# The last wide rows of a graph layer, split by result bank instead of by row

**Profile.** One profiled execution on the slowest core, in us unless ns is written; L12 is line 12 of the kernel. 1 busy time (PEld: TensorE's weight loads), 2 busy tenths in 40 slices (PEclk: granted clock), 3 DMA queues, 4 the chain that ended last, 5 costly groups with the idle time before them and its releaser, 6 DMA issues.

```text
span 244.4 us, 2432 instructions
## 1 busy us (share of the span) xinstructions
PE 209.6 (86%) x1086; PEld 87.2 (36%) x1086; DVE 41.6 (17%) x102; ACT 15.1 (6%) x34; POOL 6.1 (2%) x17
## 2 busy tenths in 40 slices
PE   0268999697869987999999898969999689997995
PEld 0143344242323532353334243414444224332354
DVE  1752033304400200023000530202100000000052
ACT  2130011101200110010000300000000000000000
POOL 6000020000000000000010000000000000000000
PEclk9999999999979997989999999979999979999999
DMA  8999999999999999999999999999999999999996
GB/s 321 429 429 429 429 428 415 430 429 442 426 429 429 436 425 429 429 429 411 410 456 422 447 431 441 415 415 463 434 415 415 456 429 400 429 429 412 416 395 268
DMA packets 6127, 102.79 MB, mean 421 GB/s; under 512 B 1266, under 2 KB 1854, under 8 KB 3046
## 3 DMA queue, kind: packets, MB, share of 16 engines
q1 hardware_dynamic: 5584, 102.37, 98.2%
q10 hardware_dynamic: 374, 0.12, 0.2%
q0 software_dynamic: 160, 0.16, 0.2%
HBM read 101.37 MB, written 1.28 MB: 420 GB/s over the span
## 4 chain that ended last, share of the span: by engine, by line
DMA 57%; PE 40%; SPq 1%; DVE 0%; issue 0%
DMA raw<-adj_group 57%; PE acc L631 33%; PE turned L631 4%; PE acc L646 1%; PE y L591 1%; PE y L596 1%; SPq L272 1%; PE y L659 0%; PE y L661 0%; SPq L263 0%; PE turned L579 0%; DVE out_sb L540 0%; SPq L268 0%; PE acc L677 0%; DVE sums L523 0%
## 5 line engine op out<-in xcount | busy, mean ns | idle before, releaser
L631 PE MATMUL acc<-raw,g_sb 128*64 128x512 f32 (+1 forms) x780 | 168.1, 579 | 20.1 <-DMA raw<-adj_group 20.1
L631 PEld LDWEIGHTS acc<-raw,g_sb 128*64 128x64 f32 x780 | 56.5, 142 | 112.3 <-issue 80.0
L631 PE MATMUL turned<-raw,g_sb 128*64 128x196 f32 x156 | 18.5, 342 | 0.1
L631 PEld LDWEIGHTS turned<-raw,g_sb 128*64 128x64 f32 x156 | 11.6, 140 | 15.9 <-issue 14.9
L448 DVE TENSOR_TENSOR out_sb<-y,bias 128x128 f32<-128x128 f32 x20 | 4.4, 283 | 55.0 <-ACT g_sb L363 55.0
L506 DVE TENSOR_TENSOR sums<-acc,rnn_bc 128x512 f32<-128x512 f32 x4 | 2.7, 688 | 63.3 <-PE acc L631 61.3
L591 PE MATMUL y<-w_both,ht 128*128 128x256 f32 (+1 forms) x40 | 12.1, 441 | 0.8 <-ACT ht L357 0.8
L591 PEld LDWEIGHTS y<-w_both,ht 128*128 128x128 f32 x40 | 8.0, 217 | 3.9 <-issue 2.7
L532 DVE TENSOR_TENSOR out_sb<-y,out_sb 128x512 f32<-128x512 f32 (+1 forms) x5 | 3.2, 636 | 25.8 <-PE y L659 21.9
L579 PE MATMUL turned<-ident,h_pairs 128*128 128x128 f32 x20 | 3.7, 315 | 4.0 <-DVE h_pairs L436 4.0
L424 DVE TENSOR_REDUCE var<-sums 128x8 f32<-128x512 f32 x5 | 3.4, 686 | 21.5 <-ACT sums L338 21.5
(11 more groups left out here) (60 smaller groups left out, 46.0 us busy)
## 6 DMA issues: line engine op xcount, KB each, us to landing
raw<-adj_group SPq DMA_DIRECT2D x9, 5120.0 KB, 27.0
raw<-adj_group SPq DMA_DIRECT2D x6, 4880.0 KB, 23.2
raw<-adj_group SPq DMA_DIRECT2D x4, 2048.0 KB, 20.6
raw<-adj_group SPq DMA_DIRECT2D x1, 4096.0 KB, 23.9
raw<-adj_group SPq DMA_DIRECT2D x1, 3840.0 KB, 22.8
raw<-adj_group SPq DMA_DIRECT2D x2, 1024.0 KB, 22.2
raw<-adj_group SPq DMA_DIRECT2D x4, 392.0 KB, 22.6
x_sb<-x SPq DMA_DIRECT2D x2, 576.0 KB, 4.4
```

The costliest lines, as they stand in the source:

```text
L631: last = nc.tensor.matmul(acc[b][s * HALF:(s + 1) * HALF, 0:width], g_sb[:, t, :], k, start=t == 0, stop=t == CH - 1, tile_position=(0, s ...
```

**Old kernel.**

| what | before |
|---|---|
| median of 3 runs | 246.09 us |
| the profiled execution, and its span | 245.87 us, 244.4 us |
| mean granted TensorE clock | 0.965 |
| TensorE busy with matmuls | 209.6 us (86%) |
| VectorE busy | 41.6 us (17%) |
| DMA | 102.79 MB, mean 421 GB/s |
| chain that ended last | DMA 57%, PE 40% |
| load of the matrix, issue to landing (most forms) | 20.6 to 27.0 us |
| store of the banks' results, 1152 KB | issued at 238.92 us, 4.5 us to landing |
| store of the last 392 nodes | issued at 242.64 us |

**Task.**

```python
h = jnp.maximum(_layernorm(x, axis=-1), 0.0)
neighbors = adj_matrix @ h
neighbors = neighbors / (num_neighbors[:, None] + EPS)
self_and_neighbor = jnp.concatenate([h, neighbors], axis=-1)
out = self_and_neighbor @ fc_w.T + fc_b
return x + jax.nn.relu(out)
```

**Modification.** The third group ends two rows earlier, at row 35. Rows 36 to 38 come as 1024-column parts: those of bank 3 in two loads (36 and 37, then 38), those of bank 4 in three loads of one row. Rows 28 to 31 of the third group are one load instead of two. The turning of bank 3 stands behind row 36 of bank 4's part, that of bank 4 behind row 38 of it, ahead of all narrow rows. `finish(3)` stands ahead of `scale(4)` in VectorE's queue.

```diff
-ROWS_READ = [(0, 39), (0, 24), (24, 38), (38, 39), (38, 39), (24, 39)]
+ROWS_READ = [(0, 39), (0, 24), (24, 36), (36, 39), (36, 39), (24, 39)]
...
 LESS = (4, 4, 4, 4, 4, 4, 4, 2, 2, 1)
-STEPS = [ALL, ALL, LESS, LESS, LESS, LESS]
-RING = [(12, 0), (12, 4), (15, 11), (32, 2), (32, 3), (82, 3)]
+ONE = (1, 1, 1, 1, 1, 1, 1, 1, 1, 1)
+TWO = (4, 4, 4, 4, 4, 4, 4, 4, 2, 2)
+STEPS = [ALL, ALL, TWO, TWO, ONE, LESS]
+RING = [(12, 0), (12, 4), (15, 11), (32, 0), (32, 3), (82, 3)]
...
-    FLIP_AFTER = {(1, 6): 0, (1, 8): 1, (1, 10): 2, (4, 38): 3, (5, 27): 4}
+    FLIP_AFTER = {(1, 6): 0, (1, 8): 1, (1, 10): 2, (4, 36): 3, (4, 38): 4}
...
-                if g in (0, G - 2):
-                    for b in COMPLETE[0] if g == 0 else (*COMPLETE[3], *COMPLETE[4]):
-                        finish(b)
+                for b in COMPLETE.get(g, ()):
+                    finish(b)
             scale_last(G - 1)
             finish_last()
```

**Forecast.** TensorE was taken to bound the end: late merged load to 235.1, first turning 235.75, stall and second turning 237.2, narrow rows 242.8 instead of 241.42. The sum of 1.4 us, taken as 1.2, gave 247.3 us, between 246.6 and 247.8.

**Effect.** Run time went up by 0.75%.

The changed kernel took 247.61 us (median of 11 runs, 247.21 to 249.02), the kernel before 246.21 us beside it (11 runs, 245.93 to 246.52). The ratio is 1.0075, with a 95% interval of 1.0062 to 1.0088: 1.8 us slower. The means, 248.09 and 246.24 us, are as far apart; the medians lie closer, at 1.4 us. The executions of the changed kernel lie on two levels with nothing between them: six from 247.21 to 247.61 us, mean 247.37, and five from 248.82 to 249.02 us, mean 248.95. The kernel before has one level. The execution recorded of the changed kernel is of the upper one (249.0 us).

The account below looks back on a forecast made before the run.

Parts of the forecast that it names:

- the end is TensorE's, not the DMA's: End of the kernel: TensorE bounds it by a narrow margin, hardly pausing from 225.77 until 241.42, the DMA already through.
- the second bank's turning: Before the narrow rows: it can't start until that bank's scaling ends, so TensorE idles 0.8 us, then turns for 0.65 us: 237.2.
- rows 28 to 31, as one load: Third group: the four rows land near 216.2; TensorE, done with the group's first four rows at 213.47, stands until then.
- this late start: Wide rows after the merged load's landing near 216.2: TensorE reaches 235.1, where it got to 234.57 before.
- From there it has 64 matmuls of whole rows and 24 of the bank parts, 88 at 0.215 us, 18.9 us: to 235.1: TensorE's wide matmuls from the merged load's landing near 216.2, with all later loads landing ahead of it.
- the terms added up to 1.4: Whole kernel: narrow rows end at 242.8 instead of 241.42, the tail behind unchanged, so the sum is 1.4 us.
- the 0.2 taken off: Whole kernel: the sum of 1.4 us was taken as 1.2, since the landing at 216.2 was inferred.
- the narrow rows, 5.6 us in the sum: After the second bank's turning: 60 narrow matmuls at 0.092 to 0.101 us take 5.6 us, ending at 242.8.

**Why the prediction had the direction and missed the size.**

The forecast was 247.3 us, 246.6 to 247.8, slower by 1.2 us. The median of 247.61 us lies inside, but the measured ratio of 1.0075, applied to the 246.09 us from which the forecast started, is 247.9 us and lies outside: the loss is 1.8 us.

- Right: the end is TensorE's, not the DMA's. In the changed kernel nothing after 216.4 us waits for a load. In its recorded execution, one of the slower ones, the end of the narrow rows moved from 241.43 to 244.56 us: TensorE starts the merged rows later, runs some of them at a lower clock, and stands for the second bank's scaling.
- Right: the second bank's turning, now directly behind that bank's last row, must stand while VectorE scales the bank. 0.8 us were forecast, 0.79 us were recorded. In the total it cost less: with rows 28 to 31 in two loads again, so that this stand was the main thing left, the kernel took 246.68 us, and 246.11 us with the turning moved back behind four narrow rows as well, a difference of 0.57 us. In the traces of the two the other 0.2 us come back in the narrow rows: 60 matmuls in one stretch take 5.44 us, in two stretches 1.61 + 4.05 = 5.66.
- Right in kind, and at most a little too large in size: rows 28 to 31, as one load, land at 216.3 to 216.4 us, near what was inferred (216.2), and TensorE waits about 2.5 us for them. For this late start 0.5 us were forecast. With the load merged in the kernel before and nothing else changed, the lower executions lie at 246.36 us against 246.05: 0.3 us. In the changed kernel it comes out as 0.5: its lower executions lie 1.1 us above the kernel before, and 0.6 were left with the load split.
- Wrong: "From there it has 64 matmuls of whole rows and 24 of the bank parts, 88 at 0.215 us, 18.9 us: to 235.1". The step priced the matmuls behind the wait at the full clock, without a term for a fall. In the recorded execution TensorE's granted clock is 0.50 (1.2 of 2.4 GHz) from 216.4 to beyond 219 us, and the first 80 of those matmuls take 18.82 us; they take 17.39 us in another execution of the same kernel in which the clock stayed at 1.00 behind a wait of the same kind (2.41 us). The same trace of before that gave the 0.215 us held the warning: behind its wait of 3.03 us at 196.45 us eight matmuls took 3.60 us instead of 1.9, at a clock of 0.5 (timeline; then the window with busy times, granted clock, DMA share and GB/s):

```profile
196.45 3.60 PE L631 MATMUL acc<-raw,g_sb 128*64 128x512 f32 x8 [3.03 <-DMA raw<-adj_group]
```

```profile
196.40:200.00 3.60, 3.55 (x10) 1.12 (x12) 0.00 (x0) 0.00 (x0) 0.00 (x0) 0.53 1.01 437
```

There it did no harm: the next loads landed later than TensorE needed them, and it was still waiting for them at 220.9 and 225.8 us. With the load split again the clock stayed at 1.00 behind the same wait, and TensorE took up the same loads at 220.93 and 225.82 us, no earlier. Behind 216.4 us no such slack is left.

The main cause of the measured loss is therefore the merged load. It opens an idle stretch of about 2.5 us in TensorE at a point from which on TensorE sets the end, and in some executions the clock falls there as well. Five of the 11 lie at 248.95 us on average, the other six at 247.37; the fall is seen in the recorded execution of the slower kind and is absent in a recorded one of the faster kind, while the others left only their times. That is 1.58 us in 5 of 11, 0.72 us on average, on top of the 1.13 us by which the faster six lie above the kernel before's mean of 246.24: 1.85 us together. Merged alone, the load cost a factor of 1.0050 (1.0028 to 1.0072) in the kernel before, with the same two levels (246.36 and 247.91 us); split again in the changed kernel, it left 1.0026 (1.0013 to 1.0039). Filling the idle stretch with 2.6 us of matmuls that nobody reads, with no load touched, kept the clock at 1.00 in the recorded execution and gave five of six executions at 247.07 to 247.33 us and none near 249; the sixth, at 248.19, isn't explained. The rest of the loss is the stand before the second turning; the order by banks, without the merged load and with the second turning back, took 246.11 us against 246.05.

That the faster executions, 1.1 us slower than before, come so near the forecast loss of 1.2 us is in part luck: the terms added up to 1.4, and the 0.2 taken off stood for doubt about the landing, which came as inferred; and the narrow rows, 5.6 us in the sum, took 5.44 us in one stretch.

The Trainium skill, in "TensorE: Matmul & The Clock Gate", section "What's actually happening", says that the array runs at 1.2 GHz after idling and at 2.4 GHz while busy, and that the instant of the change differs from run to run. The traces agree with this: granted clocks of 0.50 and 1.00, and a fall that comes before the end of the wait in one execution (0.92 on average up to 216.4 us, then 0.50, in the changed kernel) and behind it in another (1.00 up to 216.0, 0.83 in the next microsecond, then 0.50, with the load merged alone).

**What to carry to other kernels.**

Merging two loads made the first rows wait for the last ones: with two loads TensorE went on with row 28 at 213.5 us without a pause, with one it stood from 213.8 to 216.4 us. Before merging, look whether the consumer gets there before the whole load has landed. Price a new wait of TensorE as the wait and, as a risk, some matmuls behind it at half the clock (here 1.4 us, and by the times in about half of the executions), whenever no later wait will swallow them; and where a kernel shows two levels of time, compare a trace of each before explaining either. A step that needs another engine's result belongs behind work that doesn't: TensorE stood 0.79 us with the turning placed ahead of the narrow rows, and not at all with it behind four of them.

**What the runs showed of the hardware that was not expected.**

The length of a wait alone didn't decide whether the clock fell. Behind a wait of 3.03 us near 196.5 us it fell in the kernel before and stayed at 1.00 in the changed kernel with the load split. In the changed kernel's two recorded executions it stayed at 1.00 behind a wait of 3.07 us (at 197.0 us) and fell behind one of 2.63 us (at 216.44) in the one, and it fell behind 3.05 us (at 196.9) and stayed behind 2.41 us (at 216.33) in the other. Each of these places is the end of the wait. In that second execution the fall at 196.9 us came late: TensorE had already worked at full clock for 1.1 us, and then had some 3 us at 0.50 to 0.57:

```profile
196.90:198.00 1.10, 1.10 (x6) 0.48 (x8) 0.00 (x0) 0.00 (x0) 0.00 (x0) 1.00 0.97 417
198.00:199.00 1.00, 1.00 (x4) 0.24 (x2) 0.00 (x0) 0.00 (x0) 0.00 (x0) 0.57 0.99 426
199.00:200.00 1.00, 1.00 (x8) 0.64 (x6) 0.00 (x0) 0.00 (x0) 0.00 (x0) 0.50 1.06 459
200.00:201.00 1.00, 1.00 (x6) 0.32 (x4) 0.00 (x0) 0.00 (x0) 0.00 (x0) 0.50 1.22 524
```

And a matmul of 64 result rows in one column half of the array took 0.43 us for each of its two records when the next one stood in the same half, against 0.215 us on average when they stood in both halves by turns, at a granted clock of 1.00 in both cases. The kernel's wide rows go by turns as well.
